# A bias product on TensorE: contraction over 128 partitions instead of 2

**Profile.** One profiled execution on the slowest core, in us unless ns is written; L12 is line 12 of the kernel. 1 busy time (PEld: TensorE's weight loads), 2 busy tenths in 40 slices (PEclk: granted clock), 3 DMA queues, 4 the chain that ended last, 5 costly groups with the idle time before them and its releaser, 6 DMA issues.

```text
span 266.9 us, 6038 instructions
## 1 busy us (share of the span) xinstructions
PE 245.8 (92%) x1716; PEld 209.7 (79%) x1717; DVE 149.2 (56%) x547; ACT 100.8 (38%) x282; POOL 148.0 (55%) x167
## 2 busy tenths in 40 slices
PE   6589999999999999999999899999999999999930
PEld 4479899999999999999989777787777787867720
DVE  1209875645634456356752797565666665656620
ACT  2224455555555555555546522222222222213200
POOL 6000455755555545575525577777766665676650
PEclk9979999999999999999999999999999999999995
DMA  6699858667877678766779967998889898793210
GB/s 205 201 409 395 286 216 304 200 191 284 291 249 241 216 262 300 221 217 253 241 243 275 411 259 252 388 319 257 274 275 285 256 279 271 236 296 130 93 42 0
DMA packets 32470, 66.87 MB, mean 251 GB/s; under 512 B 5055, under 2 KB 13889, under 8 KB 32322
## 3 DMA queue, kind: packets, MB, share of 16 engines
q1 hardware_dynamic: 22544, 38.40, 47.3%
q0 software_dynamic: 8528, 25.70, 24.8%
q10 hardware_dynamic: 1380, 2.53, 2.5%
HBM read 38.77 MB, written 28.77 MB: 253 GB/s over the span
## 4 chain that ended last, share of the span: by engine, by line
PE 75%; DVE 7%; DMA 6%; issue 5%; POOL 3%; SPq 1%; ACT 0%; DVEq 0%; POOLq 0%
PE pre L819 19%; PE ptr L829 10%; PE pre L929 6%; DMA xg<-xT 6%; PE pre L802 5%; PE pre L806 5%; PE pre L926 5%; PE pre L804 5%; PE pre L915 4%; PE pre L933 3%; PE pre L930 3%; PE pcn L929 3%; POOL out L396 3%; PE pcn L926 2%; PE pcn L930 2%
## 5 line engine op out<-in xcount | busy, mean ns | idle before, releaser
L377 POOL DMA_INDIRECT sorted_rows<-rows,slot x64 | 73.5, 1149 | 79.6 <-ACT rows L437 42.3
L396 POOL DMA_INDIRECT out<-tile_out,tile_id x71 | 70.0, 986 | 30.2 <-issue 22.6
L429 ACT ACTIVATE hT<-pre,bias 128x128 f32<-128x128 f32 x124 | 45.5, 368 | 56.5 <-PE pre L819 47.9
L819 PEld LDWEIGHTS pre<-hT,wh 128*128 128x128 f32 x488 | 63.2, 193 | 4.0
L819 PE MATMUL pre<-hT,wh 128*128 128x128 f32 x488 | 66.1, 279 | 0.0
L829 PE MATMUL ptr<-idr,hT 128*128 128x136 f32 x256 | 41.0, 283 | 3.5 <-DMA rb_bc<-rb 3.5
L829 PEld LDWEIGHTS ptr<-idr,hT 128*128 128x128 f32 x256 | 34.6, 193 | 3.9 <-issue 3.7
L468 ACT CAST hs_hi<-pre 128x256 fp32r<-128x256 f32 x48 | 17.3, 373 | 53.2 <-PE pre L915 53.2
L929 PE MATMUL pre<-we_hi,hs_hi 128*128 x96 | 29.7, 331 | 0.1
L802 PE MATMUL pre<-x_hi,wx_hi 128*128 128x512 f32 x60 | 29.2, 486 | 0.2 <-DVE x_lo L504 0.2
L437 ACT COPY rows<-ptr 128x264 f32<-128x264 f32 x64 | 24.3, 380 | 13.3 <-PE ptr L829 8.6
(11 more groups left out here) (137 smaller groups left out, 345.8 us busy)
## 6 DMA issues: line engine op xcount, KB each, us to landing
tile_in<-sorted_rows SPq DMA_DIRECT2D x71, 264.0 KB, 3.6
rows<-x SPq DMA_DIRECT2D x16, 512.0 KB, 4.9
xg<-xT SPq DMA_DIRECT2D x15, 512.0 KB, 6.2
sorted_rows<-filler SPq DMA_DIRECT2D x8, 264.0 KB, 12.4
we<-weT ACTq DMA_DIRECT2D x1, 2048.0 KB, 15.5
out<-tile_out,tile_id POOLq DMA_INDIRECT x71, 3.8
sorted_rows<-rows,slot POOLq DMA_INDIRECT x64, 5.3
x_first<-xT SPq DMA_DIRECT2D x1, 384.0 KB, 6.2
```

The lines of the kernel that those rows point to most:

```text
L377: pool.indirect_dma_start(out=srt[:, :], out_offset=bass.IndirectOffsetOnAxis(ap=slot[bs][:, s:s + 1], axis=0), in_=rows[bs][:, s, :], in_ ...
L396: pool.indirect_dma_start(out=out_rows, out_offset=bass.IndirectOffsetOnAxis(ap=tile_id[q][:, 0:1], axis=0), in_=tile_out[q][:, :], in_off ...
L429: nc.scalar.activation(hT[s][:, j, :], acc(i, bs, s, j), ACT.Tanh, bias=bias[:, j:j + 1]).then_inc(h_ready, 1)
L819: last = mm(acc(i, bs, s, j), wh[:, k, j * P:(j + 1) * P], old[:, k, :], start=False, stop=(k == KC - 1), skip_group_check=True)
```

**Starting point.**

| what | value |
|---|---|
| three runs | 272.23, 269.69, 271.15 us; median 271.15 us |
| profiled execution | span 266.9 us |
| first stage | until about 150 us |
| PE busy | 245.8 us (92%), 1716 matmuls |
| weight loads busy | 209.7 us (79%) |
| VectorE, ScalarE, GpSimd busy | 149.2, 100.8, 148.0 us |
| chain of waits | PE 75%, DVE 7%, DMA 6%, issue 5%, POOL 3% |

**Task.**

```python
xW = jnp.einsum('ntd,dh->nth', x, Wx) + b
next_h = jnp.tanh(prev_h @ Wh + xw_t)                    # 64 steps in order, h0 = cond
logits = jnp.einsum('bsd,ed->bse', h, router_w) + router_b
probs = jax.nn.softmax(logits, axis=-1)
weights, top1 = jnp.max(probs, axis=-1), jnp.argmax(probs, axis=-1)
y_all = jnp.einsum('bsd,eod->bseo', h, expert_w) + expert_b
out = x + take(y_all, top1) * weights
```

**Modification.** The tile `be_parts` gets 128 partitions, of which GpSimd sets all to zero at the start; VectorE then writes the two bias parts into its first two rows, as before. The tile of ones becomes `two_ones`, 128 x 128, zero but for its first two rows. The bias matmul reads both over all 128 partitions.

```diff
-        be_parts = sb("be_parts", [2, E * D], F32R)
-        ones2 = sb("ones2", [2, P], F32R)
+        be_parts = sb("be_parts", [P, E * D], F32R)
+        two_ones = sb("two_ones", [P, P], F32R)
...
-            pool.memset(ones2[:, :].bitcast(F32), 1.0)
+            pool.memset(two_ones[:, :].bitcast(F32), 0.0).then_inc(g_chain, 1)
+            pool.memset(be_parts[:, :].bitcast(F32), 0.0)
...
-            pool.wait_ge(g_chain, 4)
+            pool.wait_ge(g_chain, 5)
+            pool.memset(two_ones[0:2, :].bitcast(F32), 1.0)
...
-                V.scalar_tensor_tensor(out=be_parts[:, :], in0=be_hi[:, :].bitcast(F32), scalar=sgn[:, 0:1],
+                V.scalar_tensor_tensor(out=be_parts[0:2, :], in0=be_hi[:, :].bitcast(F32), scalar=sgn[:, 0:1],
...
-                mm(py[qp][:, 0:D], ones2[:, :], be_parts[:, cols], start=True, stop=False, skip_group_check=True)
+                mm(py[qp][:, 0:D], two_ones[:, :], be_parts[:, cols], start=True, stop=False, skip_group_check=True)
```

**Outcome.** Change in run time: -3.5%.

The changed kernel takes 260.50 us in the median of four runs (260.40 to 261.26), beside 270.62 us for the kernel before; the ratio is 0.9654 with a 95% interval of 0.9599 to 0.9709. The profiled execution took 260.52 us and has a span of 258.7 us, 8.2 us less than before. The four runs of the kernel before lie between 269.69 and 272.23 us; in 19 later runs, beside the experiments, it took 269.32 us in the median. The gain is thus nearer 9 us than the 10.1 us between the two medians.

A forecast was written before the change was run, and what follows sets the result against it. TensorE sets the pace of 71 expert tiles; with the change GpSimd's 1.29 us scatter floor limits the gain. Spacings 8 us plus holes 1 to 2 us: 271.15 - 9.5 = 261.6 us; expected 262 us, range 256 to 269.

The forecast's parts named there:

- The main cause: Bias load among 128-partition loads: TensorE drains at the change from 128 rows to 2 and back, about 0.2 us either side.
- strongest rival: Gap at the bias load comes from change of data and bank, not row count: 272 us; within 1% had 0.18.
- The gain per tile on TensorE: Expert tiles: about 1.05 us of TensorE instead of 1.43, 0.4 us per tile, at most 28 us over 71 tiles.
- The cap by GpSimd: Result scatters: 0.98 us each plus a 0.30 us gap, floor 1.29 us; they follow 1.44 us apart before the change.
- Fifty to sixty of the 70 spacings: Between GpSimd's result scatters: these gain 0.14 us each, 8 us in all.
- the holes at the ends of rounds: Where GpSimd waits for TensorE to start again: another 1 to 2 us gained.
- DMA: Expert stage: DMA engines, 90% busy at 280 GB/s, may take some of the gain back; no size given.
- The zero fill: At the start, 2048 columns, 2 us on GpSimd; costs nothing, as first transposes wait for router's bias until 14.41 us.

**Why the prediction was right, and where a term was off.**

The prediction was 262 us (256 to 269); measured were 260.5 us, beside 270.6 us for the kernel before. Direction, size and mechanism held. The gain, though, was put together from one term that was nearly twice too large and another that was too small, and that they nearly cancel is luck. The 262 us also started from 271.15 us for the kernel before, which took 269.3 us in the median of 19 later runs; from there the gain is 8.8 us, where 9.5 us were forecast.

**The main cause.** The bias product read two partitions between matmuls that read 128, and at each such change TensorE started the next weight load 0.2 us late, twice per tile. With 128 rows most tiles take TensorE 1.04 us instead of 1.42. The kernel gets only about 9 us of this, as GpSimd can't scatter a tile more often than every 1.29 us. That the row count alone does it is shown: with the new tiles and zero fills kept but only two rows read, the kernel took 269.1 us beside 269.3 for the kernel before; with 64 rows 269.5 us; with 96 rows 260.6 us. The prediction's strongest rival, a gap from the change of data and bank, falls with this, since data and bank are the same in all these runs.

The prediction spoke of TensorE draining "at the change from 128 rows to 2 and back". The runs narrow that: 96 next to 128 costs nothing, so it isn't any change of count. The Trainium skill, TensorEngine Tiling (Array Packing), section Tiling Modes, says that "Changing tiling mode (not just tile) drains the TensorE", and lists row tilings of 32, 64 and 128 rows. Read by that rule, 2 and 64 rows would call for another mode than 128 and 96 rows would not, and the four row counts measured here agree with it. That it is a drain is not seen directly: the traces show the late starts.

**The gain per tile on TensorE.** Forecast: 0.4 us, at most 28 us in all. Measured: 0.38 us on most tiles, but 19.4 us in all, because from the third round on the first two of a round's twelve spacings gained nothing, and the first two rounds gained less than 0.38 us per tile as well. The gain per tile was read from one row pattern: weight loads usually start 0.11 us apart and overlap, the bias load did not, and no semaphore was open. Since TensorE still finished 13 us ahead of the last scatter, the shortfall cost nothing at the end.

**The cap by GpSimd.** Forecast: each scatter can't follow the last by less than 1.29 us, so most of the gain is hidden. Measured: all 70 spacings are 1.28 to 1.31 us, and TensorE's last matmul starts 20 us earlier while the span shrinks by 8.2. With each scatter cut to half its rows on top of the change, the spacing fell to 1.21 us and the kernel to 255.8 us, while TensorE finished no earlier (last matmul at 236.4 beside 235.9 us). With the bias product left out altogether the kernel took 260.7 us, which agrees, though TensorE didn't finish earlier in that run either.

**The mis-sized terms.** The prediction had "Fifty to sixty of the 70 spacings gain 0.14 us each, 8 us", and 1 to 2 us for the holes at the ends of rounds. In fact 36 spacings were at the 1.29 us floor already, most of them while GpSimd was working off a backlog until 188 us and again from 228 to 241 us; 30 gained, 4.3 us. The three holes at the ends of rounds gave 2.8 us, and a fourth inside a round, of which the prediction had nothing, 1.4 us. The errors nearly cancel (8.5 us against 9.5). A count of the scatters from the first to the last would have avoided them: 98.9 us in all, less 70 times 1.29 us, is 8.6 us.

**DMA.** The prediction feared that the DMA engines, 90% busy, would take some back. They were full (1.01) from 170 to 187 us, and a load of a tile took 5.2 us to land instead of 3.6 us in the median, but the scatters still kept 1.29 us, as they did after 235 us at a share of 0.16. Nothing of the time at the end was lost to them in this kernel.

**The zero fill.** Forecast 2 us on GpSimd, off the path; it took 1.80 us, and the kernel that kept the fills but read two rows lost nothing.

**What to carry to other kernels.**

A small product put between full ones is not cheap because it reads few rows: look at whether the next weight load starts while the last one still runs. If it doesn't, and no semaphore is open, pad the contraction with zeros; here 96 rows were as good as 128, and 64 as bad as 2. Keeping several small products together might do as well, but was not tried.

Before forecasting what a faster engine brings, measure the fastest spacing that the next engine in line has shown anywhere in the trace, and multiply it by its number of steps. That floor, not the time saved, gave the result here.

**What the runs showed of the hardware.**

- A matmul with 2 or with 64 rows between matmuls with 128 costs TensorE 0.38 us more than one with 96 or 128 rows (1.42 to 1.44 us beside 1.04 to 1.05 us per tile, 256 columns, granted clock 1.00). Between 2 and 64 rows nothing changes: 0.17 us idle before the load, 0.31 and 0.32 us to the next.
- An indirect scatter occupies GpSimd 0.98 us for 128 rows and 0.91 us for 64 rows of 1 KB, with 0.30 us between two, waits for semaphores included. Halving the rows brought 0.08 us of 1.29, so by these two sizes most of the cost is per instruction.
- With DMA engines at 1.01 or at 0.16 of their time GpSimd issued scatters at the same 1.29 us.
